# A closing norm with two fitted Newton steps on VectorE, and three shifts of work beside it

### What does this kernel compute?

```python
q, k, v = X @ Wq.T + bq, X @ Wk.T + bk, X @ Wv.T + bv
scores = where(j > i, -inf, q @ k.T / sqrt(1024))
x = layernorm(X + softmax(scores, axis=-2) @ v)
h = x
for blk in range(3):                 # w = (q / 7.5 - 1) * repeat(scale, 16), plus lb @ la
    y = qlora_linear(h, 2 * blk)
    y = gelu(layernorm(y, gamma[blk], beta[blk]))
    h = qlora_linear(y, 2 * blk + 1) + h
out = layernorm(x + h)
```

### What does the change do?

Four things. Newton's iteration for the inverse deviation, three steps of four operations on GpSimd and two operations for the shift, becomes two steps of three operations with fitted constants and one operation for the shift, all on VectorE. In `y1` the credit for `split_res` goes from 0.75 to 1.0 for each group. The eight residual products of the last attention chunk go from GpSimd to VectorE. The quantised tiles begin at 240 units and follow every 38.2, where they began at 205 and followed every 39.0.

```diff
@@ piece (pv_chunk)
-                    ta = pool.put(lambda e: e.tensor_tensor(r3, r3, rr, ALU.mult), t, *k_r)
+                    if np_ == 4:
+                        ta = v_tt(r3, r3, rr, ALU.mult, t, *k_r)
+                    else:
+                        ta = pool.put(lambda e: e.tensor_tensor(r3, r3, rr, ALU.mult), t, *k_r)
@@ quantised tiles
         for n in range(48):
-            at = 205 + 39.0 * n
+            at = 240 + 38.2 * n
@@ y1
             for o in range(EC):
-                pre(0.75, 0.75)
+                pre(0.75, 1.0)
@@ y3
                     yi, vi = smi[:, fo + 30:fo + 30 + np_], smi[:, fo + 28:fo + 28 + np_]
                     t1 = v_ts1(yi, vi, 1, ALU.logical_shift_right, t1)
-                    t1 = v_ts(yi, yi, -1, 0x5f3759df, ALU.mult, ALU.add, t1)
-
-                    for _ in range(3):
-                        t1 = g_tt(a, y, y, ALU.mult, t1)
-                        t1 = g_tt(c2, a, ve, ALU.mult, t1)
-                        t1 = g_ts(c2, c2, -0.5, 1.5, ALU.mult, ALU.add, t1)
-                        t1 = g_tt(y, c2, y, ALU.mult, t1)
-                if last:
-                    t1 = v_stt(nm, mean, -1.0, y, ALU.mult, ALU.mult, t1)
-                else:
-                    t1 = g_tt(a, mean, y, ALU.mult, t1)
-                    t1 = g_ts(nm, a, -1.0, 0.0, ALU.mult, ALU.add, t1)
+                    t1 = v_ts(yi, yi, -1, 0x5f1ffff9, ALU.mult, ALU.add, t1)
+
+
+                    for k1, k2 in ((0.703952253, 0.703952253 * 2.38924456), (0.5, 1.5)):
+                        t1 = v_stt(a, y, -k1, y, ALU.mult, ALU.mult, t1)
+                        t1 = v_tt(c2, a, ve, ALU.mult, t1)
+                        t1 = v_stt(y, c2, k2, y, ALU.add, ALU.mult, t1)
+                t1 = v_stt(nm, mean, -1.0, y, ALU.mult, ALU.mult, t1)
                 fin_free[i] = []
```

More of the change, by code:

```diff
@@ L235, in v_stt @@
                 out, a, s, b, op0, op1, accum_out=acc, reverse1=rev), *after)
[L237 to L241, removed]
         s_cf, s_cb, s_bv = slot(), slot(), slot()
```

### Where does the old version spend its time?

The page is one execution under the profiler, slowest core; times in us unless marked ns, Lnnn a source line. Parts: engine busy times, 40 slices in busy tenths (PEclk is TensorE's granted clock), DMA queues, the critical chain, the costliest instruction groups (busy, mean ns, idle before and its releaser), DMA issues.

```text
span 1375.7 us, 21275 instructions; the slowest of 8 cores (1363.9 to 1375.7 us)
## 1 busy us (share of the span) xinstructions
PE 1308.2 (95%) x6740; PEld 608.5 (44%) x6740; DVE 689.4 (50%) x1323; ACT 709.7 (52%) x1072; POOL 445.6 (32%) x508
## 2 busy tenths in 40 slices
PE   6999999798999999999999999998999999999988
PEld 2434444343444444444444444444544444444444
DVE  2235556443344466456553473675335534845754
ACT  3132125462212265536855784766488648847743
POOL 0142544674854345441000075014400000560142
PEclk9998999899999999999999999999999999999999
DMA  8976546796956346592101065025621010560023
GB/s 252 202 205 200 190 154 157 205 241 232 324 159 213 116 154 229 205 324 108 62 0 62 6 209 154 1 82 202 216 114 62 1 62 0 172 196 1 1 93 153
DMA packets 71372, 196.81 MB, mean 143 GB/s; under 512 B 6032, under 2 KB 14816, under 8 KB 68192
## 3 DMA queue, kind: packets, MB, share of 16 engines
q1 hardware_dynamic: 51520, 141.66, 32.5%
q0 software_dynamic: 19456, 53.62, 13.2%
q10 hardware_dynamic: 288, 0.19, 0.1%
HBM read 158.85 MB, written 46.15 MB: 149 GB/s over the span
## 4 chain that ended last, share of the span: by engine, by line
PE 74%; DMA 8%; issue 4%; POOL 4%; ACT 4%; DVE 3%; SPq 1%; POOLq 0%; DVEq 0%; ACTq 0%
PE ps L217 74%; ACT POOLT L221 4%; DMA POOLT<-sc_t 2%; POOL SM L238 2%; DMA weffs<-POOLT 2%; DVE POOLT L225 2%; DMA POOLT<-qw_t 2%; DMA POOLT<-wq 1%; SPq L105 1%; DMA POOLT<-xt 1%; POOL POOLT L449 1%; POOL POOLT L730 1%; DMA x1s<-POOLT 1%; DVE SM L1086 1%; POOL SM L241 1%
## 5 line engine op out<-in xcount | busy, mean ns | idle before, releaser
L217 PE MATMUL ps<-POOLT 128*128 128x512 bf16 (+2 forms) x5600 | 1239.1, 376 | 25.1 <-ACT POOLT L221 13.9
L217 PEld LDWEIGHTS ps<-POOLT 128*128 128x128 bf16 x5600 | 533.8, 99 | 662.7 <-issue 90.3
L221 ACT ACTIVATE POOLT<-ps,SM 128x512 bf16<-128x512 f32 (+4 forms) x396 | 263.9, 683 | 323.1 <-PE ps L217 175.6
L225 DVE TENSOR_TENSOR POOLT<-POOLT 128x512 bf16<-128x512 bf16 (+1 forms) x448 | 255.2, 605 | 209.0 <-ACT POOLT L221 188.5
L1044 POOL TENSOR_TENSOR POOLT<-POOLT 128x512 f32<-128x512 f32 x64 | 88.5, 1408 | 362.2 <-ACT POOLT L221 186.4
L225 DVE TENSOR_TENSOR POOLT<-ps,POOLT 128x512 bf16<-128x512 f32 (+1 forms) x186 | 123.7, 688 | 152.9 <-PE ps L217 100.0
L221 ACT ACTIVATE POOLT<-POOLT 128x512 bf16<-128x512 f32 (+3 forms) x186 | 126.0, 687 | 123.0 <-DVE POOLT L225 74.0
L221 ACT ACTIVATE POOLT<-POOLT,SM 128x512 bf16<-128x512 f32 (+2 forms) x120 | 109.7, 917 | 136.2 <-DVE SM L228 94.5
L221 ACT ACTIVATE POOLT<-POOLT,CF 128x512 bf16<-128x512 bf16 x192 | 154.6, 808 | 27.1 <-DVE POOLT L225 26.2
L234 DVE SCALAR_TENSOR_TENSOR POOLT<-ps,SM,POOLT 128x512 f32<-128x512 f32 x128 | 96.1, 751 | 80.4 <-PE ps L217 79.8
L217 PE MATMUL ps<-POOLT,CB 128*128 128x512 bf16 (+2 forms) x336 | 97.7, 384 | 25.8 <-DVE POOLT L225 19.1
(11 more groups left out here) (57 smaller groups left out, 296.5 us busy)
## 6 DMA issues: line engine op xcount, KB each, us to landing
POOLT<-qw_t SPq DMA_DIRECT2D x48, 512.0 KB, 5.0
POOLT<-sc_t SPq DMA_DIRECT2D x48, 512.0 KB, 6.4
POOLT<-weffs SPq DMA_DIRECT2D x24, 1024.0 KB, 7.7
POOLT<-xt SPq DMA_DIRECT2D x16, 1024.0 KB, 9.1
x1s<-POOLT POOLq DMA_DIRECT2D x16, 1024.0 KB, 8.7
POOLT<-x1s SPq DMA_DIRECT2D x8, 2048.0 KB, 12.7
POOLT<-x1s SPq DMA_DIRECT2D x64, 256.0 KB, 3.4
out<-POOLT POOLq DMA_DIRECT2D x28, 512.0 KB, 3.9
```

Source lines behind the costliest of these rows:

```text
L217: return pe.put(lambda e: e.matmul(out, lhsT, rhs, start=start, stop=stop), *after, sig=sig)
L221: return act.put(lambda e: e.activation(out, in_, func, bias=bias, scale=scale, accum_out=acc), *after)
L225: return dve.put(lambda e: e.tensor_tensor(out, a, b, op), *after)
```

### How long did it take before?

| what | before |
|---|---|
| time, median of 3 runs | 1379.9 us |
| the profiled execution: its own time, its span in the trace | 1377.2 us, 1375.7 us |
| TensorE busy | 1308.2 us (95%) |
| VectorE, ScalarE, GpSimd busy | 689.4 (50%), 709.7 (52%), 445.6 (32%) us |
| chain that ended last | TensorE 74%, DMA 8%, issue 4%, GpSimd 4%, ScalarE 4%, VectorE 3% |
| of it, GpSimd on the small tiles of line 238 / line 241 | 2% / 1% |
| TensorE's waits over the whole span: for ScalarE line 221 / VectorE line 225 / VectorE line 234 | 19.9 / 19.1 / 3.9 us |

### What was expected?

TensorE, busy for 95% of the span, was taken as the bound. Closing waits 16 us, less 1 for VectorE's load, plus 3 at the start and 2 in the crowded stretch, gave 20 us: 1360 us, between 1349 and 1371.

### Did it help?

The kernel now needs 1.5% less time.

| | time, median | kernel before, same chip | ratio, 95% interval |
|---|---|---|---|
| the change | 1356.96 us | 1378.43 us | 0.9853, 0.9825 to 0.9881 |

The kernel is 21.5 us faster; the ratio puts it at 1.5%. The profiled execution took 1359.6 us; the trace of its slowest core spans 1358.1 us.

The account below looks back on a forecast made before the run.

Parts of the forecast that it names:

- stand still for the norm: Closing stages: the norm holds TensorE, which was out of PSUM banks for 1.94 us in the first pair's timeline.
- that VectorE is the place that gives the gain: Closing norm: ten operations on VectorE need about 2.2 us, some 3 with others between; result about 5 us earlier.
- 1 us for VectorE's load: Closing stages: 1 us taken off the gain for VectorE taking on the norm's work, with the splits made earlier.
- The splits: Closing stages: earlier splits keep VectorE, which takes on the new work, from falling behind; 1 us taken off.
- Size of the closing stages: Eviction waits of 7.6 and 6.3 us and one of 2.4 us should go: about 16 us together, less 1.
- a wait of 2.4 us at the first stage's end: End of first closing stage: wait put down to the same queue on ScalarE, expected to go; 2.4 us.
- Attention: Start and crowded stretch: later tiles spare 3 us of the low-rank product's wait and 2 us of a weight-store wait.
- 3 us at the start: Start: tiles beginning 35 units later spare most of the 3.8 us wait for the low-rank product, say 3 us.
- 2 us in the crowded stretch: Crowded stretch: the shift may shorten the 7.6 us wait on a late weight store, by 2 us on average.
- The last products: Last attention chunk: its products are off the path and count as nothing.

### Why the prediction came out right, and which of its reasons did not

The forecast was 1360 us, between 1349 and 1371, from a sum of 20 us; the time is 1356.96 us, 21.5 us less than before (1378.43 us). TensorE did stand still for the norm, as forecast, and the size came out; but one reason for the gain was wrong, and two terms missed in opposite directions. That these two nearly cancel is luck.

**The main cause.** The gain comes from the closing norm's chain of small operations on GpSimd, and above all from the step that was taken out of it. With the two fitted steps left on GpSimd and nothing else changed, the kernel took 1359.44 us against 1372.96, and the two closing stretches (from the last long run of TensorE in one sequence to the first in the next, and from the last one to the end) gave 16.1 us of the 18.6 that the whole change gave there. The chain decides when PSUM banks come free. Before, the eviction started 8.5 us after the first small operation in the first pair of rows and 11.5 us after it in the second. Of these 11.5 us, 3.7 passed because the second chain stood in GpSimd's queue behind the first pair's output stores, which wait for that pair's evictions. So GpSimd took 12.2 and 11.7 us from chain to chain where TensorE needs 8.7; with one step fewer it took 10.1 and 10.2. With the whole change TensorE's waits for evictions fell from 7.6 to 1.1 us in the first closing stage and from 6.3 to 0.8 in the second. How much of this the stores' place in GpSimd's queue would give by itself was not tested.

**The step that failed: that VectorE is the place that gives the gain.** The forecast let the ten operations run on VectorE in 2.2 us, so that the result is there 5 us earlier, and took off 1 us for VectorE's load, on the condition that the splits (the low halves of the residual) are made earlier. The result did come 5.7 us earlier in the first pair, but the eviction only 2.7, and the place counted for little: with the two steps on GpSimd and the rest as changed, the kernel came to 0.9876 of the kernel before (0.9845 to 0.9906), with the change to 0.9853 (0.9825 to 0.9881), and the closing stretches differ by 0.4 and 0.8 us. By itself the move gives nothing. With the same fourteen operations moved to VectorE and nothing else changed, the kernel took 1376.03 us against 1372.96: the chain shrank from 8.3 to 4.5 us, but the products for the gelus stood behind it in VectorE's queue, ScalarE idled 5.11 us for one, and the eviction stood behind the gelus; VectorE then needed 12.7 us for a pair. With the new norm alone on VectorE it was 10.5 to 10.7 us a pair, 1360.62 us, and 12.0 us from the closing stretches.

**The splits** were forecast to keep VectorE from falling behind, and they do: with only their credit put back to 0.75 the changed kernel lost 5.3 us in the closing stretches (1361.6 us). Only on their condition does the price of 1 us for VectorE's load hold. They mend mostly what the move to VectorE breaks: with the two steps on GpSimd the rest of the change, splits included, gave 1.3 us there.

The Trainium skill, "GPSIMD Engine Reference", section "Engine selection", wants elementwise work on VectorE rather than on GpSimd. As to the length of a chain the traces agree (fourteen operations took 7.5 us on GpSimd and 3.7 us on VectorE); as to the kernel's time they do not, since VectorE was the fuller engine in this stage (before, over 921.2-939.2 us, it was busy for 15.0 us and GpSimd for 9.7). The Trainium skill, "VectorE: DVE Perf Modes", section "Rules for kernel authors", says of chained operations that their number is what to cut, not their semaphores. As to the number the traces agree: on VectorE, with the old splits, the fourteen old operations made a chain of 4.5 us and a kernel of 1376.03 us, the seven new ones 2.6 and 1360.62 us. No run varied the semaphores alone.

**Size of the closing stages: too low.** The forecast had 16 us of idle time less 1; the closing stretches gave 18.6. The idle time was sized about right: on the slowest cores before and after it fell by 8.5 us in the first stretch and 5.6 in the second, 14.1 together. But TensorE was also busy for less time with the same work, 132.50 us against 134.66 in the first and 192.13 against 194.12 in the second, 4.2 us together. Of the first 2.2 us the clock accounts for about 1.6, an estimate from 18 us at a mean granted clock of 0.91 of 2.4 GHz behind the long waits before, where it is 1.00 after. The sum counted waits only and left out what the lower clock behind them cost. The forecast also put a wait of 2.4 us at the first stage's end, for VectorE, down to the same queue. It fell to 0.5 us on the core shown; but with the two steps on GpSimd one core has it again at 2.4 us with only 0.7 us of waits for evictions, so this link is not shown.

**Attention: forecast 5 us, not found.** The tiles that begin later were to spare 3 us at the start and 2 us in the crowded stretch. The waits moved rather than went: the wait for the low-rank product left the first 222 us and came back with 3.6 us after 222; the wait of 7.6 us gave way to one of 8.8; over 50-345 us TensorE waited 18.0 us before and 18.4 after, medians over eight cores. With everything but the norm the kernel took 1371.71 us against 1372.96 (0.9978 to 1.0002), less than the 2.7 us that its closing stretches gave. The last products were rightly counted as nothing, as far as this run shows, which has them together with the tiles. The tiles were not run by themselves, so a gain of a microsecond or two from them stays open. So does where the 2.9 us between 18.6 and 21.5 come from; in the two groups of experiments the kernel before took 1372.96 and 1372.45 us, 5.5 and 6.0 less than beside the change, so they may be no gain of the change at all.

### What carries over to other kernels?

A chain of tiny operations that decides when buffers come free is to be shortened by taking operations out first; moving it to a faster engine pays only if that engine, at that stage, has room for it. Price such a move by the queue of the engine that takes it, in order, with everything that waits behind: here 4.5 us in VectorE's queue cost as much as 8.3 us on GpSimd, which had only the output stores to issue besides. Look at the queue that it leaves, too, and at more than the first round: here the stores, which wait for the result, stood ahead of the next chain and made the second round 11.5 us where the first was 8.5. Repeated stretches between marks that most cores show (here 253.0 against 264.3 us) separate variants that differ by less than whole times scatter.

### What did the runs show of the hardware?

Chains of dependent operations on 128x2 elements are paid by their number. On VectorE an operation is busy for 0.16 us and the next one starts 0.27 us after it (fourteen in 3.7 us). On GpSimd the same fourteen took 7.5 us in the first pair before, while VectorE was busy for 15.0 of 18 us (921.2-939.2 us; 16.0 in the 18 us ahead of that), and 4.7 us in the fourth (954.40 to 959.06 us), while VectorE was busy for 6.1 of 18 (950-968 us): there an operation is busy for 0.19 us and the next starts about 0.34 us after it. The same product took from 193 to 732 ns (the 80 products of 904-1000 us); what stretches it was not tested.
